# Layer 1 of a two-layer network: expert rows scattered to fixed regions while the convolution runs, in place of a gather by an inverse permutation

**Profiler page.** The page is one execution under the profiler, slowest core; times in us unless marked ns, Lnnn a source line. Parts: engine busy times, 40 slices in busy tenths (PEclk is TensorE's granted clock), DMA queues, the critical chain, the costliest instruction groups (busy, mean ns, idle before and its releaser), DMA issues.

```text
span 549.9 us, 11081 instructions
## 1 busy us (share of the span) xinstructions
PE 436.8 (79%) x2935; PEld 376.7 (69%) x2935; DVE 278.6 (51%) x1054; ACT 289.1 (53%) x714; POOL 248.6 (45%) x263
## 2 busy tenths in 40 slices
PE   3999999364999999999940389789954598999891
PEld 2565869364999998999940266577744477787771
DVE  6966537885344444444423455763456144455440
ACT  4584764941666666666631122241294376766660
POOL 2108100165444455444527777730012477777752
PEclk9999997555899999999985599799955599999996
DMA  6900000030222222222312212277028222222220
GB/s 186 305 2 0 1 1 2 0 155 15 53 66 67 67 67 67 58 69 65 65 41 52 55 52 53 76 171 218 25 52 153 62 62 73 71 76 68 76 49 0
DMA packets 46397, 38.47 MB, mean 70 GB/s; under 512 B 7085, under 2 KB 41146, under 8 KB 46112
## 3 DMA queue, kind: packets, MB, share of 16 engines
q1 hardware_dynamic: 38928, 21.94, 14.6%
q0 software_dynamic: 7440, 16.19, 12.1%
HBM read 24.99 MB, written 13.57 MB: 70 GB/s over the span
## 4 chain that ended last, share of the span: by engine, by line
PE 56%; DMA 13%; DVE 10%; issue 7%; POOL 6%; ACT 5%; POOLq 1%; DVEq 0%; SPq 0%; ACTq 0%
PE bank L744 14%; PE bank L735 12%; PE bank L714 11%; DMA xg<-rows,src 10%; PE bank L594 5%; PE bank L728 3%; PE bank L672 3%; PE bank L638 3%; POOL ws L516 3%; ACT xd L882 2%; DMA rows<-xd 2%; POOL result L548 2%; PE bank L606 1%; PE bank L651 1%; POOL xpad_lo L532 1%
## 5 line engine op out<-in xcount | busy, mean ns | idle before, releaser
L541 POOL DMA_INDIRECT xg<-rows,src x110 | 108.8, 989 | 96.2 <-PE bank L728 44.0
L744 PE MATMUL bank<-ws,hidden 128*128 128x128 f32 x880 | 121.5, 281 | 0.0
L735 PE MATMUL bank<-xgT,hidden 128*128 128x128 f32 x880 | 119.9, 281 | 0.2 <-ACT hidden L988 0.2
L735 PEld LDWEIGHTS bank<-xgT,hidden 128*128 128x128 f32 x880 | 110.4, 197 | 0.7 <-issue 0.7
L744 PEld LDWEIGHTS bank<-ws,hidden 128*128 128x128 f32 x880 | 107.2, 192 | 3.3
L516 POOL DMA_INDIRECT ws<-by_slot,pos_i x64 | 60.5, 946 | 29.2 <-issue 19.2
L988 ACT ACTIVATE hidden<-w 128x512 f32 x110 | 70.1, 638 | 4.9 <-issue 3.2
L532 POOL TENSOR_TENSOR xpad_lo<-xpad_lo,signed_id 128x576 fp32r<-128x576 f32 (+1 forms) x12 | 20.3, 1693 | 106.5 <-DVE xpad_lo L1223 106.5
L1389 DVE TENSOR_SCALAR y<-bank,wt 128x128 f32<-128x128 f32 x71 | 24.9, 351 | 81.6 <-PE bank L744 80.5
L978 ACT ACTIVATE hidden<-bank 128x512 f32<-128x512 f32 x71 | 42.4, 597 | 43.7 <-PE bank L735 43.7
L973 ACT ACTIVATE hidden<-bank,b_cols 128x128 f32<-128x128 f32 x156 | 44.6, 368 | 30.3 <-PE bank L735 30.2
(11 more groups left out here) (167 smaller groups left out, 673.4 us busy)
## 6 DMA issues: line engine op xcount, KB each, us to landing
w<-in_L_ffn_W SPq DMA_DIRECT2D x16, 512.0 KB, 6.1
by_slot<-y SPq DMA_DIRECT2D x71, 64.0 KB
rows<-xd SPq DMA_DIRECT2D x4, 1040.0 KB, 6.8
X<-in_x SPq DMA_DIRECT2D x8, 256.0 KB, 5.4
rows<-X SPq DMA_DIRECT2D x2, 1024.0 KB, 8.2
xg<-rows,src POOLq DMA_INDIRECT x110
ws<-by_slot,pos_i POOLq DMA_INDIRECT x64, 2.5
result<-y,to POOLq DMA_INDIRECT x39, 2.3
```

The source lines that it names most:

```text
L541: pool.indirect_dma_start(out=xg[t.u][:, 0:ROWS[l]], out_offset=None, in_=rows[l], in_offset=bass.IndirectOffsetOnAxis(ap=src[t.u][:, 0:1] ...
L735: ins = pe.matmul(to_, w1_tile[t.r][:, k * P:(k + 1) * P], xgT[t.r][:, :], start=True, stop=True)
L744: ins = pe.matmul(p_y[t.r][:, 0:P], hT[t.r][:, k * P:(k + 1) * P], w2_tile[t.r][:, k, :], start=(k == 0 and not l), stop=(k == FC - 1))
```

**Old kernel.**

| what | value |
|---|---|
| time, median of 3 (lowest, highest) | 555.92 us (554.12, 556.22) |
| the profiled execution: time, span | 551.75 us, 549.9 us |
| mean granted TensorE clock | 0.874 of full speed |
| busy share of the span: TensorE, its weight loads, VectorE, ScalarE, GpSimd | 79%, 69%, 51%, 53%, 45% |
| chain that ended last, by engine | TensorE 56%, DMA 13%, VectorE 10%, issue 7%, GpSimd 6%, ScalarE 5% |
| moved | 38.47 MB |

**Task.**

```python
x = x + conv3x3(layernorm(x), kernel, groups=8) + bias         # layer 1
t = tokens(x)
n = layernorm(t)
probs = softmax(n @ Ws + bs)                                   # 4096 x 8
e, w = argmax(probs), max(probs)                               # one expert for a token
t = t + w * (gelu(n @ W1[e] + b1[e]) @ W2[e] + b2[e])          # 128 -> 512 -> 128
```

**Change tried.** In layer 1, each expert gets a fixed region of 4224 rows in a DRAM tensor, and the tokens are handled in four units of eight tiles. For each unit, as soon as its convolution is added, the kernel computes the experts, a running rank and so each token's row, the weight and the normalised row; GpSimd then scatters 128 rows of 258 values (normalised row, weight, token number, residual) per tile with an indirect DMA. The reordered streams of the engines put this between the convolution's groups. SyncE fills the 128 rows behind each expert's last with rows whose token number is out of range, waits for all scatters, and loads one block of 128 rows per mixture tile with an ordinary DMA at an address read from a table. The inverse permutation, the store of rows by token and the gather are gone in layer 1. The copy of W1's tile moves from ScalarE to VectorE; the two small copies of each tile (the residual, the weight) go, and VectorE takes the token numbers from the loaded row. The results of layer 0 are fetched to a ring of four groups in place of a buffer for all eight.

```diff
-ROWS = (ROW, ROW + P)
+WIDE = ROW + P
+CAP = TOK + P
+UNIT = NT // 2
+UNITS = ALL // UNIT
...
+        rows = nc.dram_tensor("rows", [TOK, ROW], F32).ap()
+        sorted_rows = nc.dram_tensor("sorted_rows", [E * CAP + P, WIDE], F32).ap()
...
+        wide = ws[:, :, :, :].rearrange("p i t c -> p (i t c)")[:, 0:ALL * WIDE].rearrange("p (t r) -> p t r", r=WIDE)
+        fetched = xd[:, :, :].rearrange("p t r -> p (t r)")[:, 0:ALL * P].rearrange("p (g k t c) -> p g k t c", g=4, k=2, c=P)
...
-            def store_residual(s):
-                wait_emptied(sp, "CO", s, 3)
-                sp.dma_start(tokens(rows[1][:, ROW:])[s], X[:, s, :, :]).then_inc(rows_stored, 16)
-            def store_rows(l):
-                wait_all_normal(sp, f"ffn{l}", HALVES - 1)
-                sp.wait_ge(rows_ready, l + 1)
+            def store_rows():
+                wait_all_normal(sp, "ffn0", HALVES - 1)
+                sp.wait_ge(rows_ready, 1)
                 for s in range(HALVES):
-                    sp.dma_start(tokens(rows[l][:, 0:ROW])[s], xd[:, s * NT:(s + 1) * NT, :]).then_inc(rows_stored, 16)
+                    sp.dma_start(tokens(rows)[s], xd[:, s * NT:(s + 1) * NT, :]).then_inc(rows_stored, 16)
+            fills = [sp.alloc_register(f"fill{e}") for e in range(E)]
+            at_row = [sp.alloc_register(f"row_of_tile{u}") for u in range(UNROLL)]
+            def fill_regions():
+                sp.wait_ge(fill_ready, 1)
+                for e in range(E):
+                    sp.reg_load(fills[e], fill_at[0:1, e:e + 1])
+                for e in range(E):
+                    at = sp.snap(fills[e], min_val=0, max_val=E * CAP - P)
+                    sp.dma_start(sorted_rows[bass.ds(at, P), :], void[:, :]).then_inc(void_filled, 16)
+            def load_rows():
+                def step(part, t):
+                    t.wait(sp, ym_ready, UNROLL)
+                    sp.reg_load(at_row[t.u], row_tab[0:1, bass.ds(t.j, 1)])
+                    at = sp.snap(at_row[t.u], min_val=0, max_val=E * CAP)
+                    sp.dma_start(xg[t.u][:, :], sorted_rows[bass.ds(at, P), :]).then_inc(row_loaded[t.u], 16)
+                sp.wait_ge(exp_tab_ready, 2)
+                sp.wait_ge(void_filled, 16 * (E + 1))
+                sp.wait_ge(row_scattered, 16 * ALL)
+                schedule(sp, 1, {"load": 0}, step)
...
-            store_residual(0)
+            sp.wait_ge(void_ready, 1)
+            sp.dma_start(sorted_rows[E * CAP:E * CAP + P, :], void[:, :]).then_inc(void_filled, 16)
             sp.wait_ge(y2_loaded[1][3], 4 * 16)
             load_experts(1, W1b, W2b)
-            store_residual(1)
-            store_rows(1)
+            fill_regions()
+            load_rows()
...
+            def scatter_rows(k):
+                s = k // 2
+                pool.wait_ge(place_ready, k + 1)
+                pool.wait_ge(weight_ready, k + 1)
+                wait_emptied(pool, "CO", s, 2 * (k % 2) + 1)
+                for t in range(UNIT * k, UNIT * k + UNIT):
+                    if t % 4 == 0:
+                        pool.wait_ge(row_normal, t // 4 + 1)
+                    pool.indirect_dma_start(
+                        out=sorted_rows, out_offset=bass.IndirectOffsetOnAxis(ap=place[:, t:t + 1], axis=0),
+                        in_=wide[:, t, :], in_offset=None,
+                        bounds_check=E * CAP - 1, oob_is_err=False).then_inc(row_scattered, 16)
             def clear_padding():
...
                             bounds_check=TOK - 1, oob_is_err=False).then_inc(row_back[t.u], 16)
-                pool.wait_ge(rows_stored, 16 * HALVES * (1, 3)[l])
-                schedule(pool, l, {"gather": GATHERED, "scatter": 0} if l else {"gather": GATHERED}, step)
+                if l == 0:
+                    pool.wait_ge(rows_stored, 16 * HALVES)
...
                 for g in range(4):
                     fetch_choices(s, g)
-            number(1)
+            pool.wait_ge(ids_ready, 1)
+            for k in range(UNITS):
+                scatter_rows(k)
             mixture(1)
...
             turn_back(0, 0)
             convolve(0, 2)
             turn_back(0, 1)
+            turn_half("CT", 1, "conv", 0)
             convolve(0, 3)
-            turn_half("CT", 1, "conv", 0)
+            for g in (0, 1):
+                turn_tokens(1, 0, g)
+            for g in (0, 1):
+                logits(1, 0, g)
             turn_half("CT", 1, "conv", 1)
             turn_back(0, 2)
             turn_back(0, 3)
             convolve(1, 0)
-            turn_tokens(1, 0, 0)
-            turn_tokens(1, 0, 1)
+            rank(0)
+            for g in (2, 3):
+                turn_tokens(1, 0, g)
             turn_half("CT", 1, "conv", 2)
-            turn_tokens(1, 0, 2)
-            turn_tokens(1, 0, 3)
-            logits(1, 0, 0)
-            logits(1, 0, 1)
+            for g in (2, 3):
+                logits(1, 0, g)
             convolve(1, 1)
+            rank(1)
             turn_half("CT", 1, "conv", 3)
             turn_back(1, 0)
-            logits(1, 0, 2)
-            logits(1, 0, 3)
+            turn_back(1, 1)
+            for g in (0, 1):
+                turn_tokens(1, 1, g)
+            for g in (0, 1):
+                logits(1, 1, g)
             convolve(1, 2)
-            turn_tokens(1, 1, 0)
-            turn_back(1, 1)
+            rank(2)
+            turn_back(1, 2)
             convolve(1, 3)
-            logits(1, 1, 0)
-            turn_tokens(1, 1, 1)
-            turn_back(1, 2)
-            logits(1, 1, 1)
-            turn_back(1, 3)
             turn_tokens(1, 1, 2)
             logits(1, 1, 2)
+            turn_back(1, 3)
             turn_tokens(1, 1, 3)
             logits(1, 1, 3)
-            invert(1)
+            rank(3)
             mixture(1)
...
+            def normalise_rows(k, parts=(0, 1)):
+                stage, s = f"row{k % 2}", k // 2
+                n = NORMS[stage, s]
+                act.wait_ge(ln_ready, n + 1)
+                for i in parts:
+                    first_ = UNIT * (k % 2) + 4 * i
+                    for t in range(first_, first_ + 4):
+                        ins = act.activation(normal(stage, s)[:, t, :], source(stage, s)[:, t, :], ACT.Identity,
+                                             scale=ln[:, space(n), 5, t:t + 1], bias=ln[:, space(n), 6, t:t + 1])
+                    ins.then_inc(row_normal, 1)
...
-                schedule(act, l, {"bend": 1, "take_x": 3, "expert": 4, "take_w": 3}, step)
+                parts = {"bend": 1, "take_x": 3, "expert": 4}
+                schedule(act, l, parts if l else {**parts, "take_w": 3}, step)
...
             take_convolved(0, 2)
             pad(1, 0)
+            root("row0", 0)
+            turned_tokens(1, 0, (0, 1))
             take_convolved(0, 3)
             prepare(1, 1)
             pad(1, 1)
-            root("ffn1", 0)
+            load_table(ACT.Exp)
+            exp_unit(0)
+            load_table(ACT.Sqrt)
+            root("row1", 0)
+            normalise_rows(0)
             prepare(1, 2)
-            turned_tokens(1, 0, (0, 1))
+            turned_tokens(1, 0, (2, 3))
             pad(1, 2)
-            turned_tokens(1, 0, (2, 3))
             take_convolved(1, 0)
             prepare(1, 3)
+            load_table(ACT.Exp)
+            exp_unit(1)
             pad(1, 3)
             take_convolved(1, 1)
-            turned_tokens(1, 1, (0,))
+            normalise_rows(1)
+            turned_tokens(1, 1, (0, 1))
+            load_table(ACT.Sqrt)
+            root("row0", 1)
+            normalise_rows(2)
+            load_table(ACT.Exp)
+            exp_unit(2)
+            load_table(ACT.Sqrt)
             take_convolved(1, 2)
+            turned_tokens(1, 1, (2,))
             take_convolved(1, 3)
-            turned_tokens(1, 1, (1, 2, 3))
-            root("ffn1", 1)
-            normalise("ffn1", 0)
-            normalise("ffn1", 1)
-            exp_gap(1, 0)
-            exp_gap(1, 1)
-            slots(1)
+            turned_tokens(1, 1, (3,))
...
+            def choose_unit(k):
+                tall = [P, UNIT, E]
+                s, h, r = k // 2, k % 2, unit(k)
+                v.wait_ge(logits_done, HALVES + k + 1)
+                logits = p_logits[s][:, UNIT * E * h:UNIT * E * (h + 1)].rearrange("p (t e) -> p t e", e=E)
+                scale = ln[:, space(NORMS[f"row{h}", s]), 5, UNIT * h:UNIT * (h + 1), None].to_broadcast(tall)
+                then(v.tensor_tensor(lg[:, 0, r, :], logits, scale, ALU.mult))
+                then(v.tensor_tensor(lg[:, 0, r, :], lg[:, 0, r, :], bs_bc[:, None, :].to_broadcast(tall), ALU.add))
+                choose(r, 0, lg[:, 0, r, :], pick[:, 0, r])
+                v.tensor_copy(hot_b[:, r, :], hot[:, 0, r, :]).then_inc(hot_ready, 1)
+                v.tensor_tensor(lg[:, 2, r, :], lg[:, 0, r, :], pick[:, 0, r, None].to_broadcast(tall), ALU.subtract).then_inc(gap_ready, 1)
+            def weigh_unit(k):
```

(190 more changed lines are left out.)

145 lines of the change are left out of this document (84 added, 61 removed), and 7 rows, old and new, of the table TURNS.

**Outcome.** Change in run time: +14.8%.

| | before | after |
|---|---|---|
| time, median | 555.93 us (554.12 to 556.22, 4 runs) | 638.11 us (632.94 to 641.08, 4 runs) |
| ratio to before | | 1.1476, 95% interval 1.1395 to 1.1557 |
| span of the profiled execution | 549.9 us | 639.0 us |
| mean granted TensorE clock | 0.874 | 0.811 |
| first to last result of the second mixture | 439.0 to 538.3 us | 439.6 to 627.3 us |

Up to the first result of the second mixture the two executions stand 0.6 us apart. Nearly all of the 89.1 us between the spans lies in the mixture: 187.7 us from first to last result against 99.3, 88.4 more, for the same 39 tiles.

What follows compares the result with a forecast made beforehand. The prediction took TensorE's 97.4 us of work to bound the mixture. From 555.9 us, 8 us saved in the gap, 8 in the mixture and 3 charged to the convolution (-8 - 8 + 3 = -13) gave 543 us, range 532 to 555.

Steps and rivals of the forecast that it cites:

- TensorE's 97.4 us of work bound the mixture: Second mixture: once waits for gathered rows shrink, TensorE's busy time, 7.8 + 89.6 = 97.4 us, sets its length.
- 8 us of waiting for rows are saved: Second mixture: 8 of the 9 us of TensorE's remaining waiting go, less if SyncE's loads arrive late.
- The gap between the last logits and the mixture shrinks by 8 us: Between last convolution and second mixture: first tile ready near 424 us in place of 432, 8 us saved.
- The convolution pays 3 us: Convolution: turns and logits without cover, table switches and VectorE's in-order waits cost 3 us.
- Slow loads: Second mixture, rival in the follow-ups: SyncE's loads are slow or fight with result scatters; time stays over 610 us; no chance given.
- a clock that fell by itself: Second mixture, rival in the follow-ups: TensorE's clock fell for another reason; 45 us stay, time about 590; no chance given.
- The forecast way to a slower time: Convolution's end: small steps, waits and queued last scatters delay it 20 us against 16 saved; 560 us; slower by over 0.5%: 0.08.

**Why the prediction was wrong.**

**The main cause.** The change made the mixture's row buffers live until VectorE's last use of them. The kernel before copied residual and weight out two tiles ahead and gave the buffer back; the changed one reads both from the buffer when it forms the result, so the load of tile t+3 waits for the result of tile t-1 (four buffers). TensorE turns tile t+3 before it projects tile t down. One result therefore needs a whole round of load, turn and down-projection after the last: 4.94 us a tile (187.7 us over 38) in place of 2.61. With a 0.23 us copy put back and the load waiting for it in place of the result, the kernel took 533.49 us in place of 638.11; with the turn moved from three tiles ahead to two it took 551.23 us; and in the kernel before, the early release taken away alone gave 700.16 us (one execution) against 556.43.

**TensorE's 97.4 us of work bound the mixture, and 8 us of waiting for rows are saved.** This is the step that failed. The prediction saw that loads "still wait for a buffer used four tiles before", and priced that as a part of 8 us. It never asked how far ahead the consumer stands in its in-order stream: four buffers less three tiles of lead leave one tile of slack, 2.25 us at TensorE's pace, for a round that needs 4.8 us. It did not mention the two removed copies, of residual and weight, which had released the buffer; the only copy that it counted as gone was ScalarE's of W1's tile. The mixture, from first to last result, took 88.4 us more where 8 less were forecast: a miss of 96 us.

The 97.4 us were mis-sized too. With the copy put back TensorE's waits for rows, the first tile's aside, are 0.4 us, results come every 2.22 us, and the mixture is 14.9 us shorter than in the kernel before (84.4 against 99.3), not 8. TensorE is then busy for 89.7 us in the mixture (424 to 531 us). The clock is not the reason, as it was full in the middle of both. The kernel before, then the one with the copy put back (window in us, its length, busy time of TensorE, its weight loads, VectorE, ScalarE, GpSimd, then TensorE's granted clock, DMA share, GB/s):

```profile
450.00:510.00 60.00, 54.59 (x404) 46.61 (x405) 28.37 (x156) 41.56 (x137) 45.61 (x46) 1.00 0.25 71
450.00:510.00 60.00, 60.00 (x483) 53.73 (x481) 38.38 (x160) 34.71 (x134) 26.07 (x27) 1.00 0.32 85
```

At 18 matmuls a tile that is 2.67 us a tile, 2.43 of them busy, against 2.24, all of it busy. In the kernel before a tile without a wait also took 2.25 us, from the turn at 439.65 us to that at 441.90. The next turn, which had to wait, came 2.69 us later, though TensorE was idle for only 0.28 us of them:

```profile
441.90 0.27 PE L728 MATMUL bank<-ident,xg 128*128 128x128 f32 x1
...
444.59 0.33 PE L728 MATMUL bank<-ident,xg 128*128 128x128 f32 x1 [0.28 <-DMA xg<-rows,src]
```

So the 97.4 us already held part of the cost of the waits for gathers, and TensorE's own need is about 2.25 us a tile. Which of the changes (loads in place of gathers, W1's copy on VectorE) removed these waits was not taken apart.

**The gap between the last logits and the mixture shrinks by 8 us, as only the last unit's work stays there.** Right. From the last group's logits (start of the last matmuls: 399.73 us before, 410.63 after) to the first turn of the mixture it was 31.75 us and is now 22.62, 9.1 us less. The whole-array normalisation and the 2 MB store are gone from it; eight scatters at about 1.3 us each, the last one landing 4.0 us later, and one load of 2.25 us took their place. (The prediction read the gather that landed at 432.7 us as the first; the first tile's turn began at 431.5. That is an error of about 1 us, and the saving does not hang on it.)

**The convolution pays 3 us, for TensorE's added waits.** Right in kind, too small by 8. The last convolution ended at 392.0 us before and ends at 405.8 now, and the last logits come 10.9 us later. Counted from 310 us, TensorE's idle time up to there rose by 3.2 us (10.8 to 14.0), and its busy time by 7.7 (78.9 to 86.6), of which 5.7 are in the convolution's matmuls, the same in both kernels. In the changed kernel's timeline, between two convolutions:

```profile
382.20 1.22 PE L678 MATMUL bank<-ident,ws 128*128 128x128 f32 x8 [1.14 <-DVE xpad_lo L1601]
...
384.29 0.63 PE L678 MATMUL bank<-ident,ws 128*128 128x128 f32 x4 [0.87 <-DVE ws L1607]
...
385.51 2.61 PE L756 MATMUL bank<-router_c,X 128*128 128x8 f32 x16 [0.59 <-ACT X L964]
...
387.97 4.19 PE L813 MATMUL bank<-xpad_hi,conv_hi 128*128 128x512 f32 x9
```

The same nine matmuls in the kernel before:

```profile
376.93 2.57 PE L714 MATMUL bank<-xpad_hi,conv_hi 128*128 128x512 f32 x9
```

Each pause is about 1 us, but after them the first nine convolution matmuls take 4.19 us at a granted clock of 0.50 (387.9 to 392 us), where they took 2.57 us at 1.00. From 349 to 392 us the granted clock is 0.78; before it was 0.92. The prediction charged the pauses and not the slower matmuls behind them. These 10.9 us eat the 9.1 saved in the gap, which is why the first turn comes at 433.3 us (431.5 before) where about 427 was forecast (424, and 3 for the convolution). No run took this part of the change apart; it is read from the traces, and it varies. From the first convolution matmul to the last logits took 97.2 us in the changed kernel, 96.8 and 95.6 in its two variants with the same instructions there, and 87.5 and 90.1 in the kernel before and its variant with the buffer held: a cost of 5.5 to 9.7 us.

**Slow loads, or a clock that fell by itself?** Neither. The 39 loads of 129 KB take 2.1 us from issue to landing in the changed kernel, less than a gather (2.7 to 3.0 us for three of them in the kernel before), and they are the same loads in the kernel with the copy put back, which takes 533.49 us. The Trainium skill, in DMA: Bandwidth & Descriptors, section Anatomy of one DMA, gives about 2.0 us of fixed cost and 436 GB/s for a DMA issued by GpSimd; an estimate from that page for 129 KB is 2.3 us, and the trace's 2.04 us on SyncE's queue is near it. By that estimate 2.0 of the 2.3 us are fixed, so more lead would hide what a smaller load would hardly shorten; no run here varied its size.

The clock was a consequence. From 440 to 620 us the changed kernel's granted clock is 0.72, a mix of stretches at 2.4 GHz (1.00 from 503.5 to 509.5 us) and at 1.2 GHz (0.50 from 509.5 to 515.7 us), with pauses of about 2 us in each tile; with the copy put back it is 0.96 from 433 to 530 us, and with the turn two tiles ahead the down-projection's matmuls take 292 ns in place of 361. The Trainium skill, in TensorE: Matmul & The Clock Gate, Part 1, says that the throttled clock is the default and that activity releases it; the trace agrees: eight up-projection matmuls took 1.92 us at a granted clock of 0.50 just after the 18 us pause ahead of the mixture, and those of a later tile, with TensorE busy in between, 1.06 us at 1.00.

**The forecast way to a slower time**, 20 us of delay from late units and queued scatters, did not happen to that size: the last logits came 10.9 us later, the last unit's scatters waited for its weights and not for earlier scatters, and the first turn moved by 1.8 us. The kernel came out slower by a path to which the prediction gave no price.

**What to carry to other kernels.**

When a change removes a small copy, ask which buffer that copy released, and count the lead anew. Take the number of buffers, less the tiles by which the consumer's in-order stream runs ahead of the step that releases them, times the pace of a tile. That must cover a whole round: release, issue, latency, first use, and the work from there to the next release. Here it was 1 x 2.25 us against 4.8 us. If no engine is busy in a stretch and the pace is the sum of one load and a few instructions, look for this loop before blaming the load. Here a copy of 0.23 us a tile took 104.6 us off the changed kernel (some 5 of them lie ahead of the mixture in the profiled executions and are not its work), and one tile less of lead 86.9 us.

**What the runs showed of the hardware that was not expected.**

- Pauses of TensorE cost more than themselves. In the changed kernel's mixture its busy time rose from 97 to 136 us for the same matmuls, with a mean of 361 ns for one of the down-projection in place of 289, at a mean granted clock of 0.72. With the copy put back it is 288 ns and the busy time 89.7 us. Short waits cost busy time at the full clock too: 2.43 us a tile against 2.24 from 450 to 510 us.
- The indirect scatters of full rows cost GpSimd 1.28 us each (0.98 and 0.30 of issue), about as much as the gathers (1.24), and landed later than a plain load of the same size: a median of 2.9 us after the issue, and 4.0 us for the last, against 2.1 us.
